# One attention's keys computed in an earlier layer's scatter, and a reordered readback before the next attention

## What was changed

Three things are done. First, a new class `EarlyKeys` computes all eight batches of layer 2's keys inside the expert block of layer 0, ahead of the first tile, with two PSUM banks and two staging buffers, and writes them to `x_keys`; layer 2's attention (`keys_made=True`) only stacks them. Second, in layer 2's expert block the order of the lead-in of layer 3 changes: VectorE does the remaining part of the keys of two batches before the readback and of the third after the fourth tile, and the transfers are issued in another order. Third, the first 8 heads of batch 0 get their scores and maxima (`score_first`, `find_first_maxima`) in that block, after the twelfth tile; the attention block then starts with the turn of these maxima.

```diff
+class EarlyKeys:
+    BANKS = (5, 7)
+    def __init__(self, c, ctx, tag):
+        self.wk = c.sb("ek_wk", [P, KD, D], ctx=ctx)
+        self.hl = c.sb("ek_hl", [P, 2, 2, KD, S], F32R, ctx)
...
+    def project(self, pe, b):
+        if b == 0:
+            pe.wait_ge(*self.weights_in(16))
+        pe.wait_ge(*self.rest(b - 1))
+        for ch in range(KD):
+            for k in range(KD):
+                ins = self.c.nc.tensor.matmul(self.bank(b)[:, ch], self.wk[:, k, ch * P:(ch + 1) * P],
+                                              self.c.ctxT[:, k, b * S:(b + 1) * S], start=(k == 0), stop=(k == KD - 1))
+        ins.then_inc(self.projected.sem, 1)
+    def lead(self, act, b):
+        act.wait_ge(*self.projected(b + 1))
+        if b >= 2:
+            act.wait_ge(*self.sent[b % 2](16 * (b // 2)))
+        self.c.nc.scalar.copy(self.hl[:, b % 2, 0], self.bank(b)).then_inc(self.put.sem, 1)
+    def less(self, dve, b):
+        dve.wait_ge(*self.put(b + 1))
+        self.c.nc.vector.tensor_tensor(self.hl[:, b % 2, 1], self.bank(b), self.hl[:, b % 2, 0].bitcast(F32),
+                                       ALU.subtract).then_inc(self.rest.sem, 1)
+    def send(self, sp, b):
+        sp.wait_ge(*self.rest(b + 1))
+        sp.dma_start(self.c.dram["x_keys"][b]...).then_inc(self.sent[b % 2].sem, 16)
...
     # xattn_phase
+            nc.gpsimd.memset(mx, 0.0).then_inc(mstep.sem, 1)          # set_consts: now ahead of the gathers
...
+        def score_first(pe):
+            pe.wait_ge(*rows_set(32))
+            pe.wait_ge(*k_in[0](16 * K_LOADS))
+            pe.wait_ge(*q_in[0](16 * 6))
+            for h in range(HALF):
+                pe.wait_ge(*max_put(h - 1))
+                score(0, h, 0)
+                score(0, h, 1)
+        def find_first_maxima(dve):
+            dve.wait_ge(*mstep(1))
+            for h in range(HALF):
+                maximum(dve, 0, h)
...
             if not ahead:
-                send_keys(sp, 0)
+                if keys_made:
+                    stack_keys(sp, 0)
+                    stack_keys(sp, 1)
+                    stack_keys(sp, 2)
+                else:
+                    send_keys(sp, 0)
                 send_queries(sp, 0)
...
-            for k in range(STEPS):
+            if ahead:
+                turn_maxima(0, 0)
+            for k in range(STEPS // 2 if ahead else 0, STEPS):
                 step(-1, k)
-                if k == 2:
+                if k == (5 if ahead else 2):
                     pe.wait_ge(*loaded(16 * n_loads))
                     project_values(0)
-                elif k == 4:
+                elif k == 4 and not ahead:
                     turn_maxima(0, 0)
-                elif k == 5 and not ahead:
+                elif k == 5 and not (ahead or keys_made):
                     project_keys(pe, 2)
...
                     elif k == 3:
-                        if b + 3 < B:
+                        if b + 3 < B and not keys_made:
                             project_keys(pe, b + 3)
...
     # expert_phases, SyncE
+            if early:
+                early.fetch(sp)
+                for b in range(B):
+                    early.send(sp, b)
...
                 nxt.fetch_weights(sp)
-                for b in range(3):
-                    nxt.send_keys(sp, b)
-                    nxt.stack_keys(sp, b)
-                for b in range(2):
-                    nxt.send_queries(sp, b)
-                    nxt.stack_queries(sp, b)
+                nxt.send_keys(sp, 0)
+                nxt.send_keys(sp, 1)
+                nxt.stack_keys(sp, 0)
+                nxt.send_keys(sp, 2)
+                nxt.stack_keys(sp, 1)
+                nxt.send_queries(sp, 0)
+                nxt.stack_queries(sp, 0)
+                nxt.send_queries(sp, 1)
+                nxt.stack_queries(sp, 1)
+                nxt.stack_keys(sp, 2)
     # TensorE
+            if early:
+                c.keep_busy(6, 0)
+                for b in range(B):
+                    early.project(pe, b)
+                    c.keep_busy(1, 0)
             turn(0)
...
                     c.keep_busy(2, 0)
+                nxt.score_first(pe)
             pe.wait_ge(*back[2 + ahead](16 * top * QUART))
     # ScalarE
+            if early:
+                for b in range(B):
+                    early.lead(act, b)
             put_tile(0)
     # VectorE
+                for b in range(B):
+                    early.less(dve, b)
                 with dve.Fori(0, NT) as t:                # x += passed * xn, as before
...
-                for b in range(3):
+                for b in range(2):
                     nxt.rest_keys(dve, b)
...
                 if ahead and t == 3:
                     nxt.find_moments(dve, 0, ins)
+                    nxt.rest_keys(dve, 2)
                     for b in range(2):
                         nxt.normalise_rows(dve, b)
-                elif ahead and t % 4 == 3 and t < 12:
-                    nxt.rest_queries(dve, t // 8)
+                elif ahead and t in (6, 9):
+                    nxt.rest_queries(dve, t // 9)
+                elif ahead and t == 11:
+                    nxt.find_first_maxima(dve)
```

More of the change, by code:

```diff
@@ L57 @@
 QK_SCALE = 8.0
-SIGNALS = """rows_turned rows_put moment_step dve_step dve_pair pool_step variance powered normed turned xT_put kept mask_step ctx_staged qk_proj
+SIGNALS = """early_key_projected early_key_put early_key_rest rows_turned rows_put moment_step dve_step dve_pair pool_step variance powered normed turned xT_put kept mask_step ctx_staged qk_proj
 qk_put v_proj v_put scored max_put max_turned q_topped scored_T exped weighed summed o_normed o_turned o_put y_done
@@ L465, with bank, fetch, finish @@
 project_keys turn_rows project_queries set_rows lead_keys put_rows lead_queries find_moments scale_queries rest_keys
-normalise_rows rest_queries weights_in scaled""")
-def xattn_phase(c, tag, masked=False, scale=0.25, biased=False, scale_in=False, room=None):
+normalise_rows rest_queries weights_in scaled score_first find_first_maxima""")
+class EarlyKeys:
+    BANKS = (5, 7)
+    def __init__(self, c, ctx, tag):
+        self.c, self.tag = c, tag
+        self.wk = c.sb("ek_wk", [P, KD, D], ctx=ctx)
+        self.hl = c.sb("ek_hl", [P, 2, 2, KD, S], F32R, ctx)
+        self.weights_in = c.sig("early_weights_in")
+        self.projected, self.put, self.rest = (c.sig("early_key_" + n) for n in ("projected", "put", "rest"))
+        self.sent = [c.sig("early_even_sent"), c.sig("early_odd_sent")]
+    def bank(self, b):
+        return self.c.ps[:, self.BANKS[b % 2]].rearrange("p (c t) -> p c t", c=KD)
+    def fetch(self, sp):
+        sp.dma_start(self.wk[:], self.c.dram[self.tag + "wk"]).then_inc(self.weights_in.sem, 16)
+    def project(self, pe, b):
[18 more added lines that the diff above has]
+        sp.wait_ge(*self.rest(b + 1))
+        sp.dma_start(self.c.dram["x_keys"][b].rearrange("(a p) t -> p a t", p=P),
+                     self.hl[:, b % 2].bitcast(F32).rearrange("p a c t -> p (a c) t")).then_inc(self.sent[b % 2].sem, 16)
+    def finish(self, sp):
+        for par in range(2):
+            sp.wait_ge(*self.sent[par](16 * (B // 2)))
+    def spent(self):
+        self.weights_in.spent(16)
+        for sgn in (self.projected, self.put, self.rest):
+            sgn.spent(B)
+        for sgn in self.sent:
+            sgn.spent(16 * (B // 2))
@@ L478, in xattn_phase @@
+def xattn_phase(c, tag, masked=False, scale=0.25, biased=False, scale_in=False, room=None, keys_made=False):
     nc, ctx, dram = c.nc, ExitStack(), c.dram
@@ L517, in xattn_phase @@
         warm = sb("warm", [1, 1])
+        mx = (room[:, NT + 9:NT + 11].rearrange("p a d -> p (a d)").rearrange("p (h t n) -> p h t n", h=2, t=2)
+              if ahead else sb("mx", [P, 2, 2, P])[:])
         pT = c.xn[:].rearrange("p a d -> p (a d)").rearrange("p (h k q) -> p h k q", h=SLOTS, k=2)
@@ L543, in fetch_weights @@
         def fetch_weights(sp):
-            sp.dma_start(wk[:], dram[tag + "wk"]).then_inc(kw_in.sem, 16)
+            if not keys_made:
+                sp.dma_start(wk[:], dram[tag + "wk"]).then_inc(kw_in.sem, 16)
             if masked:
@@ L567, in stack_keys @@
         def stack_keys(sp, b):
-            sp.wait_ge(*k_sent(16 * b + 16))
+            if not keys_made:
+                sp.wait_ge(*k_sent(16 * b + 16))
             if b >= K_BUFS:
@@ L600, in turn_rows @@
                 pe.wait_ge(*q_rest(b))
-            elif b < 3:
+            elif keys_made and b < 2:
+                pe.wait_ge(*q_rest(b))
+            elif b < 3 and not keys_made:
                 pe.wait_ge(*k_rest(b + 1))
@@ L718, in rest_queries, with score, maximum @@
             ins.then_inc(q_rest.sem, 1)
+        def score(b, h, qt):
+            r, n = 64 * (h % 2), h // 2
+            ins = nc.tensor.matmul(c.ps[:, M_BANK + h % 2, qt * S:(qt + 1) * S],
+                                   qs[r:r + ROWS_M, b % Q_BUFS, n, qt * P:(qt + 1) * P],
```

(93 more changed lines are left out.)

8 lines of the change are left out of this document (5 added, 3 removed).

## The program it belongs to

```python
def attention(x, ctx, Wq, bq, Wk, bk, Wv, bv, Wo, bo, scale):   # layer 2; layer 3 is alike
    q = heads(x @ Wq + bq)
    k = heads(ctx @ Wk + bk)          # depends on ctx alone, not on x
    v = heads(ctx @ Wv + bv)
    attn = softmax(einsum('bhqd,bhkd->bhqk', q, k) * scale)
    return merge(einsum('bhqk,bhkd->bhqd', attn, v)) @ Wo + bo
...
# experts: the tokens of one expert are gathered, go through its two matrices, and are summed back by weight
out = sum_e combine[t, e] * (act(x[t] @ W1[e]) @ W2[e])
```

## The kernel as it stood

| what | value |
|---|---|
| median of 3 executions | 2521.04 us (2519.08 to 2527.99) |
| the profiled execution: own time, and span | 2516.74 us, 2515.0 us |
| busy share of the span | TensorE 88%, weight loads 65%, VectorE 49%, ScalarE 41%, GpSimd 21% |
| layer 0's scatter | first issue 264.17 us, last issue 284.25 us, seen complete and first tile fetched 286.95 us |
| layer 2's attention | block starts 1317.96 us, first scores 1346.41 us, first step with both passes 1361.5 us |
| layer 3's readback and attention | first gather 1960.10 us, block of the attention starts 2019.88 us |

### One profiled run, no edit

The page is one execution under the profiler, slowest core; times in us unless marked ns, Lnnn a source line. Parts: engine busy times, 40 slices in busy tenths (PEclk is TensorE's granted clock), DMA queues, the critical chain, the costliest instruction groups (busy, mean ns, idle before and its releaser), DMA issues. The chain is left out here.

```text
span 2515.0 us, 42800 instructions
## 1 busy us (share of the span) xinstructions
PE 2220.0 (88%) x13592; PEld 1642.0 (65%) x13593; DVE 1240.0 (49%) x2762; ACT 1043.7 (41%) x2555; POOL 537.7 (21%) x556
## 2 busy tenths in 40 slices
PE   7997398669998999898899998979999499889998
PEld 4664398434565874466785665559999356568887
DVE  4664200379776229876435664100000366567764
ACT  1663132214565533466533662114444136553332
POOL 1000300310122430121651000310000510054443
PEclk9999699789999999999999999989999799999999
DMA  6651143110000000000006521113321635110001
GB/s 192 167 160 70 67 156 107 40 42 0 26 0 15 26 17 0 26 0 6 9 7 155 134 66 74 46 65 109 106 106 38 179 96 128 36 35 20 26 26 34
DMA packets 78556, 164.28 MB, mean 65 GB/s; under 512 B 15265, under 2 KB 58369, under 8 KB 68833
## 3 DMA queue, kind: packets, MB, share of 16 engines
q1 hardware_dynamic: 69456, 140.68, 18.8%
q0 software_dynamic: 7680, 20.98, 2.7%
q10 hardware_dynamic: 1296, 1.02, 0.2%
HBM read 114.96 MB, written 47.32 MB: 65 GB/s over the span
## 5 line engine op out<-in xcount | busy, mean ns | idle before, releaser
L1089 DVE TENSOR_REDUCE xa_mx<-ps 128x2 f32<-128x512 f32 x384 | 246.8, 686 | 79.9 <-PE ps L819 77.8
L1005 ACT ACTIVATE xn_tok<-ps 128x512 f32<-128x512 f32 x384 | 211.1, 602 | 52.5 <-PE ps L827 50.3
L142 PE MATMUL ps<-ones 128*128 128x384 f32 (+1 forms) x432 | 155.8, 487 | 65.3 <-DMA xn_tok<-rows_out,rows_back 27.1
L2250 PE MATMUL ps<-lo_w,lp_hs 128*128 128x512 f32 x384 | 176.0, 610 | 4.4 <-ACT lp_hs L2297 2.8
L819 PE MATMUL ps<-xa_ks,xa_qs 48*128 48x256 f32 (+1 forms) x768 | 156.3, 317 | 22.7 <-DVE xa_mx L1089 7.2
L1598 ACT ACTIVATE xn_T<-ps,ex_b 128x128 f32<-128x128 f32 x296 | 108.8, 368 | 150.4 <-PE ps L1553 130.3
L819 PEld LDWEIGHTS ps<-xa_ks,xa_qs 48*128 48x128 f32 (+1 forms) x768 | 105.6, 188 | 93.6 <-DVE xa_mx L1089 53.3
L142 PEld LDWEIGHTS ps<-ones 128*128 128x128 f32 x432 | 86.0, 220 | 106.5 <-issue 42.4
L827 PE MATMUL ps<-xa_qs,xa_ks 49*128 49x256 f32 (+1 forms) x768 | 150.2, 315 | 1.8 <-ACT xn_tok L1005 1.8
L1553 PEld LDWEIGHTS ps<-xn_T,ex_w 128*128 128x128 f32 x1184 | 139.6, 194 | 4.5 <-issue 2.6
L1625 DVE TENSOR_TENSOR room<-ps,ex_b 128x256 f32 x37 | 15.7, 425 | 256.8 <-PE ps L1560 250.0
(11 more groups left out here) (385 smaller groups left out, 5099.0 us busy)
## 6 DMA issues: line engine op xcount, KB each, us to landing
xa_ks<-x_keys SPq DMA_DIRECT2D x144, 128.0 KB
xa_qs<-x_queries SPq DMA_DIRECT2D x144, 128.0 KB, 3.7
ex_w<-in_L0f_w_dram SPq DMA_DIRECT2D x16, 1024.0 KB, 7.1
ex_w<-in_L2f_w_dram SPq DMA_DIRECT2D x16, 1024.0 KB, 6.9
x_keys<-xa_khl SPq DMA_DIRECT2D x24, 512.0 KB
x_queries<-xa_qhl SPq DMA_DIRECT2D x24, 512.0 KB
ex_stage<-rows_in POOLq DMA_DIRECT2D x64, 128.0 KB
ge_w<-in_L3f_w_dram SPq DMA_DIRECT2D x16, 384.0 KB, 3.1
```

The costliest lines, as they stand in the source:

```text
L142: self.nc.tensor.matmul(self.ps[:, bank, 0:wide * P], self.ones[:], self.ones[:].unsqueeze(1).to_broadcast([P, wide, P]), start=True, stop ...
L1005: nc.scalar.activation(pT[:, h % SLOTS].rearrange("p k q -> p (k q)"), c.ps[:, S_BANK + (HEADS * b + n) % 3], ACT.Exp).then_inc(exped.sem, 1)
L1089: nc.vector.tensor_reduce(mx[:, half, :, col], c.ps[:, M_BANK + h % 2].rearrange("p (t n) -> p t n", t=2), AX_X, ALU.max).then_inc(max_put ...
L2250: ins = nc.tensor.matmul(c.ps[:, 3 * tt + n, :], hs[:, k, tt * P:(tt + 1) * P], wqkv[:, k, n * INNER:(n + 1) * INNER], start=(k == 0), sto ...
```

## Forecast, written ahead of the run

TensorE sets the pace in layer 2's attention, transfers and wait order in its readback and layer 0's scatter. Gains of 13 and 10 us less 4 us lost: about 19 us under 2521, so 2502 us, range 2491 to 2514.

## Timing with the edit

Run time stayed within half a per cent, up by 0.38%.

The changed kernel takes 2532.69 us (median of 18 executions), the kernel before 2521.68 us in 18 executions beside it. The ratio of the comparable executions is 1.0038, with a 95% interval of 1.0024 to 1.0052: slower by about 9.6 us. Two of the changed kernel's executions (3264 and 11709 us) were disturbed, and the ratio leaves them out. The forecast was 2502 us.

The account below looks back on a forecast made before the run.

Parts of the forecast that it names:

- The readback, forecast 10 us faster: Layer 2's readback into layer 3's attention: gathers 4 us earlier, lead-in 7 us gained, 1 us of extra maxima; sum 10 us.
- GpSimd, freed from its 7 us idle, starts the second half of the gathers earlier: Layer 2's readback: second gather half up to 7 us earlier; dense transfers, eight maxima and a memset leave 4 us gained.
- The attention's lead-in inside the readback: Layer 3's attention, first scores to first full step: half the scores made before, maxima's trip starts at once; 7 us gained.
- 1 us of extra maxima: Layer 2's readback: cost of the extra maxima, 1 us, set against the 7 us gained in the attention after it.
- the 9 of 17.2 us that it takes: Layer 3's attention: 17.2 us pass from first scores to first full step; it takes 9 us of it, so 7 gained.
- Layer 2's attention, forecast 13 us faster: Layer 2's attention without key projections: five batches give back 9 us and the lead-in 4 us; sum 13 us.
- each batch gives back 1.8 us: Layer 2's attention: batches 21.2 us apart with a key projection, 19.45 without; 1.8 us each, five give 9 us.
- the 9 forecast: Layer 2's attention: five batches without key projections, 1.8 us each, give back 9 us.
- the lead-in up to the first full step, forecast 4 us shorter: Layer 2's lead-in loses key projections; query path through DRAM stays, SyncE issues three stackings before it; only 4 us gained.
- Layer 0, forecast 4 us slower: Layer 0's scatter: idle engines fit most key work; 4 MB of writes, late first tile, VectorE's row passing lose 4 us.
- The rival case, 2528 us: Writes slow scatter, hold first tile some 20 us; readback gains nothing, layer 2's 13 us stays: 2528 us; no own chance.

## Looking back

### Why the prediction was wrong

The kernel became slower by 9.6 us (ratio 1.0038, 1.0024 to 1.0052) where 19 us less were forecast. Taking the terms one by one:

**The readback, forecast 10 us faster, was 6.6 us slower (77.3 to 83.9 us from the first gather to the first full step of the attention); this is the largest loss and the main cause.** The step that failed was that GpSimd, freed from its 7 us idle, starts the second half of the gathers earlier and everything behind it follows, for 4 us of gain: it took it for granted that the first queries, which are made in the same time, would be handed on as promptly as before. The idle time did vanish: 32 gathers and the variance step now go out without a break, the last is issued 40.7 us after the first instead of 48.4, and their transfers end after 43.2 us instead of 52.1. But while they go out, the results of TensorE for the first queries reach ScalarE late: the copy 7.6 us and the cast 10.3 us after the matmuls' recorded ends, where both followed within 0.1 us in the kernel before. First scores, maxima and the adds behind them all wait, and the attention's block starts 70.9 us after the first gather instead of 59.8.

Three kernels without the early keys have such delays too: 7.4 and 10.4 us with the whole readback part of the change (ratio 1.0018, 1.0001 to 1.0035), 4.2 and 13.3 us without the early scores (1.0022, 1.0000 to 1.0043), 3.9 and 14.4 us with six key loads moved behind the queries. Only when GpSimd is made to pause for the first queries are they gone: both hand-overs take 0.05 us or less and the ratio is 1.0003 (0.9986 to 1.0020). The time that the pause gives back isn't resolved by itself, since 1.0003 and 1.0022 have overlapping intervals, and its stage gains 2.5 of the 6.4 us lost: the gathers' transfers end 10 us later, and the first full step still comes 81.2 us after the first gather. That the delays come and go with the pause is plain in the traces; what they cost in time is read from the stages.

Two more places in the traces bear on it. In layer 0 of the changed kernel, where GpSimd issues scatters without a break and no key is loaded, two hand-overs took 5.0 and 6.2 us. And in the kernel before, the pause had split the gathers: its four hand-overs of queries lie 1.7 to 12.4 us behind the start of the second half. In no trace is a hand-over that waited for TensorE alone more than 0.8 us late when it falls less than 13 us into such an unbroken run of indirect transfers, and those from 14 us on, in layer 0 and in this readback, are 2.3 to 14.4 us late. So the new order didn't only close a gap, it moved the first queries into the late part of an unbroken run. Why a long run delays them isn't shown. ScalarE starts 0.02 to 0.03 us after the semaphore's recorded rise in all seven late hand-overs of the readback whose rise is recorded, so the lateness lies before that; TensorE's ends are modelled, and whether the last matmul itself or only its signal was late stays open, though four further matmuls have recorded starts 2 us or more before the rise, up to 13 us.

**The attention's lead-in inside the readback: the mechanism was right, one term too small.** Forecast were 7 us gained, against 1 us of extra maxima, from making half of the first batch's scores early; how the 7 follow from the 9 of 17.2 us that it takes isn't worked out there. In the kernels without the early keys, block to first full step fell from 17.9 to 10.2 us by it, 7.7 us. But the block itself starts 4.0 us later for it, and not 1, since VectorE's last adds stand behind the maxima (69.8 us from the first gather, against 65.8 without them). In the whole change the stretch from the block to the first full step fell from 17.5 to 13.0 us.

**Layer 2's attention, forecast 13 us faster, took as long as before (209.1 to 209.2 us).** The price of a key projection was right: the first period without one and without a wait is 19.44 us, against 21.24 before. The step that failed was "each batch gives back 1.8 us", taken from TensorE's work alone. It overlooked that SyncE now issues twelve loads of queries and keys in a row over the maxima's trip through DRAM; TensorE waits 0.75 to 2.50 us at four batch starts, and three of the four periods are 20.2 to 20.5 us. So the full steps gave back 2.0 us of the 9 forecast, and with the keys' move alone nothing (165.5 us, 165.6 before). And the lead-in up to the first full step, forecast 4 us shorter, grew by 2.1 us: 18 key loads go out ahead of the store of the first queries, which took 8.2 us to land. With the stackings spread out, that store was issued 6 us behind six loads and took 4.9 us, first scores came 3.7 us sooner than with the keys' move alone, three of four periods were 19.44 or 19.45 us, and the full steps took 159.9 us, while twelve loads over the first maxima cost 7 us there; that kernel measured 0.9989 (0.9969 to 1.0008), the keys' move alone 1.0004 (0.9987 to 1.0021). These two intervals overlap, so that the gain from spreading is read from the stages, not from the times. The Trainium skill says in "DMA: Bandwidth & Descriptors", section "Queues, rings and completion order", that each DMA engine consumes the descriptors of one ring in order; the store's 8.2 us behind 18 loads agree with it.

**Layer 0, forecast 4 us slower, was 2.5 us slower: the size was nearly right, the mechanism not.** The forecast laid the loss to the writes of the keys beside the scatter and to the order of the work ahead of the first tile. All eight projections do stand ahead of it, and it is turned 29.2 us after the first scatter instead of 25.1. But at TensorE's own pace the projections would have been done by about 288 us, and the tile could have been turned at about 288.9 us, sooner than the 289.3 of before (an estimate: its fetch is issued at 286.55, and from issue to turn 2.3 us passed before). What put it off to 293.7 were the two late hand-overs of 5.0 and 6.2 us, which stopped TensorE for 3.36 us and let its granted clock fall, so that the next projection took 1.6 us longer. That the sum came out near is luck; whether the writes help to make those hand-overs late isn't shown. Of the 4.1 us the experts made up 1.6. With the keys' move alone the stage took 205.1 us, 1.9 more than before.

**The rival case, 2528 us, was too mild.** It let the readback gain nothing and took layer 2's 13 us for sure. In fact layer 2 gave none of its 13 us and the readback lost. The remaining 2.0 us of the trace's difference lie in layer 3's full steps (162.8 to 164.8 us); with the readback's part alone they took 162.5 us. They were not pursued. Nor do the parts make up the whole: the keys' move alone (1.0004) and the readback's part alone (1.0018) come to about 5.5 us together, against 9.6 us for the change. Their intervals are wide enough to allow for the rest, but no run assigns it.

### What to carry to other kernels

An idle gap of one engine can protect another's path: before closing it, list what runs in it and behind it, and see whether those hand-overs are still prompt in the new trace. Work taken off the busy engine is only worth its duration while the next wait is farther away than that; here a trip of the maxima through DRAM stood less than 2 us behind TensorE. And when a producer is moved far ahead, its consumer's loads tend to be issued in one block: put them behind the short, urgent stores and reads, not ahead of them.

### What the runs showed of the hardware

Hand-overs between TensorE and ScalarE take 0.04 us in most rows here. In all four kernels in which GpSimd issued 32 indirect gathers without a pause, those that fell 23 to 35 us behind the first gather took 3.9 to 14.4 us; the cast of the first queries came 45.2 to 45.5 us after the first gather in each of them, about 2 us after the gathers' last transfer (42.8 to 43.3 us). In the three kernels with early keys, those that fell 14.1 to 16.7 us behind the first of 16 scatters, issued without a pause, took 5.0 to 6.2 us. The casts of the third keys, 13.1 to 14.2 us behind the first gather, found their semaphore raised 0.0 to 5.8 us after TensorE's end, in the kernel before 3.0 us; there it cost nothing, since the cast waited longer for a store. Hand-overs up to 12.9 us into such a run, or in or behind a break of 8.3 to 10.3 us between the halves' issues, took 0.14 us or less, but for one of 0.8 us at 12.0 us. The reason is open. The Trainium skill says in "Perfetto Trace Analysis", section "Tensor Engine Instruction (MATMUL, LD_WEIGHTS)", that the profiler estimates TensorE's end times and doesn't observe the array's drain; no run here tells whether the work or the signal was late.

A store of 512 KB issued on the same queue behind 18 loads of 128 KB was seen complete 8.2 us after its issue, one issued 6 us behind six such loads 4.9 us; in the readback a like store took 2.8 us.
